# A gated cross-attention and feed-forward block: another order of loads and another split of work in the opening, and the feed-forward branches exchanged

### What is the reference?

```python
def rope(x):                       # pairs of neighbouring features are rotated by cos, sin of the position
    x0, x1 = x[..., 0], x[..., 1]
    return stack((x0 * cos - x1 * sin, x1 * cos + x0 * sin))

def xattn(Q, K, V, mask):          # 16 heads of 32, causal and padded softmax
    q, k, v = rope(Q @ Wq.T), rope(K @ Wk.T), V @ Wv.T
    return softmax(where(mask & causal, q @ k.T / sqrt(32), -inf)) @ v @ Wo.T + bo

def ffn(x):                        # wg, wu, wd: int32 weights / 127
    return (silu(x @ wg.T) * (x @ wu.T)) @ wd.T

x = x + tanh(g_xattn) * xattn(layernorm(x), ctx, ctx, mask)   # x, ctx: 32 x 256 x 512 float32
x = x + tanh(g_ffn) * ffn(layernorm(x))
```

### What does the change do?

SyncE loads the first ctx, k's weight and the first x ahead of the constants, and q's weight behind them. ScalarE rounds q's weight, and VectorE splits it, in the middle of `body(-2)` instead of ahead of it; the gate's tanh and the scaling of the bias move as well. VectorE normalises x of batches 0 and 1, finishes the rotation of q of batch 0 and splits ctx of batch 1; GpSimd did this before. The statistics of batch 1 are taken in `body(-1)`, and their inverse deviation on GpSimd between the two halves of k's rotation of batch 0. The check of the feed-forward weights (`scan_piece`) moves from step 9 of a body to step 2 of the following one. In the feed-forward phase TensorE's two branches change places.

```diff
--- before.py
+++ after.py
@@ -267,10 +267,11 @@
 
         @block.sync
         def _(sp):
-            for dst, src in ((identity, ident), (cos_sb, cos), (sin_sb, sin), (causal_sb, causal)):
-                sp.dma_start(dst[:], src).then_inc(consts_loaded, 16)
-            sp.dma_start(gate[:, :], g_xattn.to_broadcast([P, 1])).then_inc(consts_loaded, 16)
-            sp.dma_start(gate_bo[:, :], bo.to_broadcast([P, D])).then_inc(consts_loaded, 16)
+            def load_consts():
+                for dst, src in ((identity, ident), (cos_sb, cos), (sin_sb, sin), (causal_sb, causal)):
+                    sp.dma_start(dst[:], src).then_inc(consts_loaded, 16)
+                sp.dma_start(gate[:, :], g_xattn.to_broadcast([P, 1])).then_inc(consts_loaded, 16)
+                sp.dma_start(gate_bo[:, :], bo.to_broadcast([P, D])).then_inc(consts_loaded, 16)
 
             def load_weight(n):
                 if n >= 2:
@@ -356,9 +357,10 @@
                 store_x2(b + -1)
                 load_ctx(b + 3)
 
+            load_ctx(Batch(0))
             load_weight(0)
-            load_ctx(Batch(0))
             load_x(Batch(0))
+            load_consts()
             load_weight(1)
             load_weight(2)
             load_weight(3)
@@ -426,19 +428,25 @@
                                             ALU.subtract).then_inc(out_split, 1)
 
             def body(b):
-                for t in range(TT):
-                    normalise(b + 2, t)
+                if b.row >= 0:
+                    for t in range(TT):
+                        normalise(b + 2, t)
                 rope("k", b + 1, 0)
+                if b.row == -1:
+                    inverse_std(b + 2)
                 rope("k", b + 1, 1)
                 split_out(b + -1, 2)
-                rope("q", b + 1, 0)
+                if b.row >= 0:
+                    rope("q", b + 1, 0)
                 split_out(b + -1, 3)
-                rope("q", b + 1, 1)
+                if b.row >= 0:
+                    rope("q", b + 1, 1)
                 residual(b + -1)
-                if not (b + 2).is_first:
+                if b.row >= 0:
                     split_ctx(b + 2)
                 split_out(b, 0)
-                inverse_std(b + 3)
+                if b.row > -2:
+                    inverse_std(b + 3)
                 split_out(b, 1)
 
             split_ctx(Batch(0))
@@ -452,8 +460,9 @@
 
         @block.scalar
         def _(act):
-            act.wait_ge(consts_loaded, 16 * CONSTS)
-            nc.scalar.activation(gate[:, :], gate[:, :], ACT.Tanh).then_inc(gate_ready, 1)
+            def gate_tanh():
+                act.wait_ge(consts_loaded, 16 * CONSTS)
+                nc.scalar.activation(gate[:, :], gate[:, :], ACT.Tanh).then_inc(gate_ready, 1)
 
             def round_weight(n):
                 name = list(weights)[n]
@@ -544,6 +553,8 @@
                         copy_v(b + 1, (s - 6) // 2)
                     if s in (6, 9):
                         round_x(b + 2, (s - 6) // 3)
+                    if b.row == -2 and s == 9:
+                        round_weight(1)
                     if s in (1, 5):
                         round_out(b + -1, 2 + s // 4)
                     if s in (12, 14):
@@ -561,7 +572,7 @@
                                      ACT.Copy).then_inc(passage.x_rounded, 1)
 
             round_weight(0)
-            round_weight(1)
+            gate_tanh()
             body(Batch(-2))
             round_weight(2)
             body(Batch(-1))
@@ -571,8 +582,16 @@
 
         @block.vector
         def _(dve):
-            dve.wait_ge(gate_ready, 1)
-            nc.vector.tensor_scalar(gate_bo[:, :], gate_bo[:, :], gate[:, 0:1], None, ALU.mult).then_inc(gate_bo_ready, 2)
+            def scale_bo():
+                dve.wait_ge(gate_ready, 1)
+                nc.vector.tensor_scalar(gate_bo[:, :], gate_bo[:, :], gate[:, 0:1], None, ALU.mult).then_inc(gate_bo_ready, 2)
+
+            def normalise(b):
+
+                dve.wait_ge(rstd_ready, b.count(1, 1))
+                for t in range(TT):
+                    nc.vector.tensor_scalar(x_raw[:, t, :], x_raw[:, t, :], moments[:, t, 0:1], rstd[:, t:t + 1],
+                                            ALU.subtract, ALU.mult).then_inc(xn_ready, 1)
 
             def split_weight(n):
                 name = list(weights)[n]
@@ -620,12 +639,31 @@
                 if b.exists:
                     rope_product(rope_sin, name, b, u, sin_sb[:, :, :]).then_inc(rope_read[name], 1)
 
+            def finish_rope(name, b, u):
+
+                dve.wait_ge(rope_read[name], b.count(2, u + 1))
+                nc.vector.tensor_tensor(rope_sum[:, u, :, :], rope_sum[:, u, :, :], rope_sin[:, u, ::-1, :],
+                                        ALU.add).then_inc(rope_added[name], 1)
+                dve.wait_ge(rope_added[name], b.count(4, 2 * u + 1))
+                nc.vector.tensor_copy(t_hi[name][:, :, u, :], rope_sum[:, u, :, :]).then_inc(rope_added[name], 1)
+                dve.wait_ge(rope_added[name], b.count(4, 2 * u + 2))
+                nc.vector.tensor_tensor(t_lo[name][:, :, u, :], rope_sum[:, u, :, :], t_hi[name][:, :, u, :].bitcast(F32),
+                                        ALU.subtract).then_inc(rope_split[name], 1)
+
             def round_ctx(b):
                 if b.exists:
 
                     dve.wait_ge(projected["v"], b.count(TT, 0))
                     dve.wait_ge(ctx_loaded, b.count(16, 16))
                     nc.vector.tensor_copy(ctx_hi[:, :, :], ctx_raw[:, :, :]).then_inc(ctx_rounded, 1)
+
+            def split_ctx(b):
+
+
+                dve.wait_ge(projected["v"], b.count(TT, 0))
+                dve.wait_ge(ctx_rounded, b.count(1, 1))
+                nc.vector.tensor_tensor(ctx_lo[:, :, :], ctx_raw[:, :, :], ctx_hi[:, :, :].bitcast(F32),
+                                        ALU.subtract).then_inc(ctx_split, 1)
 
             def padding(b):
 
@@ -737,10 +775,6 @@
 
             def body(b):
                 for s in range(H):
-                    if b.row == PIECES * HT and s == 9:
-                        mark_wide()
-                    elif 0 <= b.row < PIECES * HT and s == 9:
-                        scan_piece(b.row)
                     if b.row == B and s == 2:
                         normalise_opening()
                         flag_wide()
@@ -749,6 +783,10 @@
                             split_opening_x(u)
                     mask_scores(b, s)
                     copy_probt(*b.head(s - 2))
+                    if s == 2 and 1 <= b.row <= PIECES * HT:
+                        scan_piece(b.row - 1)
+                    if s == 2 and b.row == PIECES * HT + 1:
+                        mark_wide()
                     if s % HG == 0:
                         scale_out(*b.group(s // HG - 2))
                     if s % HG == 1:
@@ -759,36 +797,52 @@
                     if s == 3:
                         rope_cos("q", b + 1, 0)
                         rope_sine("q", b + 1, 0)
+                        if b.row == -1:
+                            finish_rope("q", b + 1, 0)
                     if s == 4:
                         padding(b + 1)
                     if s == 5:
                         rope_cos("q", b + 1, 1)
                         rope_sine("q", b + 1, 1)
+                        if b.row == -1:
+                            finish_rope("q", b + 1, 1)
                     if s in (7, 10):
                         split_x(b + 2, (s - 7) // 3)
+                    if b.row == -2 and s == 10:
+                        split_weight(1)
+                        scale_bo()
                     if s in (7, 14):
                         build_mask(b + 1, s // 14)
                     if s == 8 and not (b + 2).is_first:
                         round_ctx(b + 2)
+                        if b.row == -1:
+                            split_ctx(b + 2)
                     if s in (11, 12):
                         add_residual(b + -1, s - 11)
-                        statistics(b + 3, s - 11)
+                        if b.row > -2:
+                            statistics(b + 3, s - 11)
+                    if b.row == -1 and s == 0:
+                        for t in range(TT):
+                            statistics(b + 2, t)
+                        variance(b + 2)
+                    if b.row == -1 and s == 4:
+                        normalise(b + 2)
                     if s == 13:
-                        variance(b + 3)
+                        if b.row > -2:
+                            variance(b + 3)
                         if b.row == B - 1:
                             opening_statistics()
                     if s == 15:
                         rope_cos("k", b + 2, 0)
                         rope_sine("k", b + 2, 0)
 
-            dve.wait_ge(consts_loaded, 16 * CONSTS)
             first = Batch(0)
             round_ctx(first)
             for t in range(TT):
                 statistics(first, t)
             variance(first)
```

(6 more changed lines are left out.)

### What does the profiler show before the change?

How to read it: one execution, slowest core, us unless ns; L and a number is a source line. 1 busy time by engine, 2 the same in 40 slices (tenths; PEclk the granted TensorE clock), 3 DMA queues, 4 the chain that set the end, 5 groups by cost and what they waited for, 6 DMA issues and landing times. The chain is left out here.

```text
span 2391.2 us, 51062 instructions
## 1 busy us (share of the span) xinstructions
PE 2317.6 (97%) x17666; PEld 2081.4 (87%) x17666; DVE 1469.2 (61%) x4653; ACT 1142.4 (48%) x3795; POOL 852.1 (36%) x839
## 2 busy tenths in 40 slices
PE   4999999999999999999978999999999999999999
PEld 4888888888888888888858999999999999999998
DVE  3677776776767767667647555555555555555554
ACT  2666666666666666666664222222222222222222
POOL 5667667676676676766620000000000000000000
PEclk9999999999999999999998999999999999999999
DMA  5888888988888888887754010000000001100100
GB/s 157 153 163 153 162 158 149 162 154 158 161 150 161 151 160 161 141 153 143 126 103 137 19 36 36 20 35 36 36 19 36 36 19 36 36 32 23 36 36 19
DMA packets 100290, 230.84 MB, mean 97 GB/s; under 512 B 16832, under 2 KB 21440, under 8 KB 99520
## 3 DMA queue, kind: packets, MB, share of 16 engines
q1 hardware_dynamic: 100032, 227.54, 47.2%
HBM read 94.31 MB, written 32.51 MB: 53 GB/s over the span
## 5 line engine op out<-in xcount | busy, mean ns | idle before, releaser
L1103 ACT ACTIVATE th<-gu_ps 128x256 f32<-128x256 f32 x384 | 148.2, 386 | 771.6 <-PE gu_ps L1255 771.6
L473 ACT ACTIVATE prob<-prob,neg_max 128x128 f32<-128x128 f32 (+1 forms) x1024 | 452.6, 446 | 32.7 <-DVE neg_max L654 32.4
L1182 DVE SCALAR_TENSOR_TENSOR silu<-th,gu_ps 128x256 f32<-128x256 f32 x384 | 161.8, 421 | 490.7 <-ACT th L1103 490.6
L1087 POOL TENSOR_TENSOR ffn_rstd<-ffn_var_eps,ffn_minus_half 128x2 f32<-128x2 f32 x31 | 21.4, 689 | 1064.5 <-DVE ffn_var_eps L1164 1064.5
L488 ACT ACTIVATE probt<-probt_ps 128x384 f32<-128x384 f32 x384 | 188.8, 492 | 346.2 <-PE probt_ps L921 343.8
L654 DVE CUSTOM_DVE_ANT_0 prob<-score_ps,mask_sb 128x128 f32<-128x128 f32 (+1 forms) x1024 | 319.4, 349 | 20.6 <-PE score_ps L906 19.4
L1267 PE MATMUL down_ps<-ffn_hi,hid_lo 128*128 128x512 f32 x768 | 304.3, 396 | 0.0
L1267 PE MATMUL down_ps<-ffn_hi,hid_hi 128*128 128x512 f32 x768 | 302.4, 394 | 0.9 <-DVE hid_lo L1195 0.9
L921 PE MATMUL probt_ps<-identity,prob 128*128 128x128 f32 x1536 | 261.8, 280 | 8.0 <-ACT probt L488 5.2
L1255 PE MATMUL gu_ps<-xnt_hi,ffn_hi 128*128 128x256 f32 x1536 | 250.7, 285 | 5.3 <-issue 5.3
L1255 PE MATMUL gu_ps<-xnt_lo,ffn_hi 128*128 128x256 f32 x1536 | 247.3, 283 | 3.8 <-issue 3.8
(11 more groups left out here) (113 smaller groups left out, 5692.4 us busy)
## 6 DMA issues: line engine op xcount, KB each, us to landing
k_stack<-kt_hi SPq DMA_DIRECT2D x256, 128.0 KB, 4.6
q_stack<-qt_hi SPq DMA_DIRECT2D x256, 128.0 KB, 6.1
w_stage<-in_ctx_t SPq DMA_DIRECT2D x32, 512.0 KB, 5.8
w_stage<-in_x SPq DMA_DIRECT2D x32, 512.0 KB, 6.9
k_stack<-kt_lo SPq DMA_DIRECT2D x128, 128.0 KB, 4.6
q_stack<-qt_lo SPq DMA_DIRECT2D x128, 128.0 KB, 6.8
x_res<-in_x SPq DMA_DIRECT2D x32, 512.0 KB, 7.1
out_y<-x_res SPq DMA_DIRECT2D x32, 512.0 KB, 2.6
```

Source lines behind the costliest of these rows:

```text
L473: last = nc.scalar.activation(prob[:, h % 4, lo:hi], prob[:, h % 4, lo:hi], ACT.Exp, bias=neg_max[:, h % 4, t:t + 1], scale=-1.0, accum_ou ...
L1087: nc.gpsimd.tensor_tensor(rstd[:, :], var_eps[:, :], minus_half[:, :], ALU.pow).then_inc(rstd_ready, 1)
L1103: nc.scalar.activation(th[:, k % 2, :], gu_ps[k % 3][:, 0:S], ACT.Tanh, scale=0.5 * DEQ).then_inc(tanh_done, 1)
L1182: nc.vector.scalar_tensor_tensor(silu2[:, k % 2, :], th[:, k % 2, :], 1.0, gu_ps[k % 3][:, 0:S], ALU.add, ALU.mult).then_inc(silu_done, 1)
```

### How fast was the old version?

| what | value |
| --- | --- |
| time, median of 3 runs | 2391.95 us (2387.97 to 2392.93) |
| profiled execution: time, span | 2392.97 us, 2391.2 us |
| TensorE (PE) busy | 2317.6 us, 97% |
| VectorE (DVE) busy | 1469.2 us, 61% |
| ScalarE (ACT) busy | 1142.4 us, 48% |
| GpSimd (POOL) busy | 852.1 us, 36% |
| TensorE busy in 0 to 20, 20 to 60, 60 to 80 us | 0.00, 26.77, 18.21 us |
| TensorE busy in 200 to 900 us | 693.93 us |
| TensorE busy in 1250 to 1270 us | 10.94 us |
| VectorE's check of a piece of the weights, each of 24 | 940 ns |

### What happened to the run time?

The kernel now needs 0.89% less time.

The changed kernel takes 2369.68 us (median of 4 runs, 2368.74 to 2371.96) against 2391.97 us before in the same comparison (2387.97 to 2392.93). The ratio is 0.9911, interval 0.9894 to 0.9929: 22.3 us less, faster by 0.7 to 1.1%. The profiled execution took 2370.19 us.

A forecast was written before the change was run, and what follows sets the result against it. TensorE was taken to bound the kernel nearly everywhere, so only its idle stretches, the opening and the passage into the second phase, could shrink: 2391.95 - 14 - 4 + 1 = about 2375 us, range 2367 to 2384 us.

The forecast's parts named there:

- the opening: Start of the kernel, up to the first score: TensorE's idle time there shortened, minus 14 us in the sum.
- the check: Check of the feed-forward weights, moved from step 9 to step 2: paid in VectorE's slack, cost nothing.
- the passage: TensorE's way into the second phase: narrow branch first, reached without a jump, 4 us taken back; jump at end costs at most 1 us.
- The first transpose: Opening, TensorE: first transpose at 14 us instead of 24.65 us, 10.5 us earlier, by normalising on VectorE and earlier loads.
- the 4 to 5 us of the forecast: Opening: with ctx, k's weight and x loaded first, statistics and inverse deviation come some 4 to 5 us earlier.
- The first score: End of the opening, TensorE: first score near 48 us instead of 62.14 us, minus 14 us.
- TensorE's wait ahead of k's second projection: Opening: 4.95 us wait for the second ctx's low part falls to about 2 us, with VectorE rotating q and splitting ctx.
- q's copies: Opening: q's stacked copies, which the first score awaits, leave some 14 us earlier.
- strongest counter-case: Attention: check just ahead of q's rotation delays masking 0.9 us in each of 24 batches, making 2397 us; slower given 0.03.
- the 1 us of the forecast: End of the kernel: the jump over the other branch, moved there, costs at most 1 us before the last store.

### Why was the prediction right or wrong?

**The main cause.** The change gained 22.3 us (2369.7 against 2392.0 us, ratio 0.9911) by three things. The opening gave about 9 us: with only the changes of the opening the kernel took 2380.2 us against 2389.5 us, 9.3 us less. The place of the check of the weights gave some 5 us: moving it on top of that opening took the kernel from 2380.2 to 2375.4 us, 4.8 us less. The order of the branches gave some 5 to 6 us: exchanging them on top of that opening, with the check in its old place, took it from 2380.2 to 2374.6 us, 5.6 us less. These times come from one comparison, and the parts add up to 19.7 us. The changed kernel was measured in another one, so the 2.6 us that are left can't be placed; against its time there, the kernel with the check put back took 4.9 us more, and the one with the branches put back 5.7 us more. The single traces show more, 6.7 us for the check and 7.2 us for the branches.

**The total.** 2375 us with 2367 to 2384 us was forecast, and 2369.68 us measured. The range held, but the opening was sized too large (14 us for about 9), the check too small (nothing for some 5) and the passage a little too small (3 us net for 5 to 6). That the sum came within 5.3 us is in part luck: the errors of the parts cancelled.

**The first transpose, 10.5 us earlier: right.** It moved from 24.65 to 14.14 us, since k's weight, ctx and x were loaded first and VectorE normalised two tiles in 1.00 us where GpSimd took 5.78 us. That normalisation began 5.7 us earlier (12.99 against 18.72 us), a little more than the 4 to 5 us of the forecast.

**The first score, forecast 14 us earlier: too large.** It came 9.2 us earlier in the changed kernel's trace (52.94 against 62.14 us) and 10.4 to 12.2 us earlier in seven other traces of kernels with this opening or a slight variant of it. The forecast took TensorE's wait ahead of k's second projection as falling from 4.95 to 2 us, and q's copies as leaving 14 us earlier. The wait fell to 2.81 us. The copies are the term that failed most: their first was issued 11.0 us earlier (42.36 against 53.33 us), and their last landed 9.2 us earlier (52.85 against 62.05 us). q was split at 38.39 us, but in SyncE's order a load of x stood ahead of the copies and waited for TensorE's transposes.

TensorE had a new wait too. The work moved to VectorE formed a line there: rotation of q, padding, then x of batch 1, at which TensorE arrived 3.31 us too early, and the granted clock was 0.50 from 34.4 to 41.2 us. The Trainium skill, "TensorE: Matmul & The Clock Gate", Part 1, says that a monitor sets the clock by how busy TensorE has recently been; the trace agrees, the fall comes within an idle stretch. In the kernel before, the two chains had ended together: TensorE ended its projection at 62.06 us. With x normalised ahead of that line, the clock stayed at full and k's projection began at 43.3 us instead of 46.1 us, yet the first score came only at 50.80 us, held by q's copies, which landed at 50.71 us. With q's copies issued earlier they landed at 49.86 us, and it was TensorE that came last, 51.73 us. With both, the first score came at 49.94 us, but VectorE then stood 5.90 us for a load that had been pushed back, and the kernel gained 19.2 us in all, no more than without these edits. So three chains (TensorE's projections, q's copies, the next x) end within some 2 to 3 us of each other; the forecast named the first two, took both as 14 us earlier, and left out what the new order on VectorE and SyncE adds to them.

**The check of the weights, forecast 0: wrong.** The prediction took its 0.94 us as hidden in VectorE's slack wherever it stands, and gave as its strongest counter-case that it would cost at its new place. It was the old place that cost. There it followed the cast of ctx, which takes 0.69 us alone and up to 2.8 us when GpSimd's addition of the residual starts first: in 18 of 23 batches the cast ended 0.54 to 0.56 us after that addition, and in three more 0.56 us after the GpSimd instruction ahead of it. The Trainium skill, "SBUF — State Buffer", Who interferes with whom, says that the two engines share one pair of ports, that a cast can need it, and that whoever comes first holds it for the whole instruction. The trace agrees in both directions: in the two batches in which the cast came first and GpSimd was free, it took 0.69 us, and the addition 2.88 and 2.92 instead of 2.39 us. Behind cast and check stands the masking of scores, for which TensorE waits: what the two take together beyond 3.04 us, that is a cast beyond 2.1 us, was lost nearly one for one. With the check put back and made twice as long, what a cast took beyond 1.27 us was lost, batches 1 to 24 lost 26.6 us, and the kernel took 2392.6 us against 2374.6 us with the single check put back. At its new place the check isn't behind that cast, and batch after batch takes 36.9 us.

**The passage, forecast 4 us gained and up to 1 us lost at the end: the mechanism right, the size too small.** A jump over the branch that isn't wanted stood ahead of the second phase. Idle time of 5.29 us ahead of the first matmul became 2.79 us, and a stall of 3.77 us behind four matmuls vanished; with the half clock behind them that is 7.2 us from the end of attention to the end of the kernel. That pair of traces is the extreme: over all nine the means differ by 4.8 us, and the times by 5.6 and 5.7 us. The forecast counted the stall and left out both the first wait and the clock. The Trainium skill, "Runtime: NRT & Kernel Launch", Instruction fetch mechanics, says that fetching runs on sequentially and that a taken branch outside its window has to wait for a fetch; the traces agree in that the branch instruction takes 3.36 to 3.77 us wherever it is taken, in all nine, and 0.08 to 0.09 us where it isn't, and in that both waits go with the jump and come back with it (5.29 and 3.47 us). They don't show the fetch itself. Only 2.5 us of the taken branch were lost ahead of the first matmul, as TensorE waits there for the rounding of the first weights anyway. The price of the jump isn't fixed: with the opening changed alone the waits were 4.97 and 1.79 us. At the end the jump costs 0.6 us, within the 1 us of the forecast, as the last matmuls and stores are under way meanwhile.

**What stays open.** The changed kernel's trace gives back 1.5 us in the last batches of attention, the other seven traces between -0.1 and 1.5 us. The mean granted clock of the last 50 us of attention was 0.93 before and 0.87 after; whether this is the cause was not tested. A few batches lose 0.3 to 0.9 us that their cast doesn't explain, some of them with the check moved. Why the stall of 3.77 us comes only behind four matmuls is not shown either. The opening alone took less in its profiled execution (2375.65 us) than in its median (2380.2 us), so a single trace of it is good to some 4 us only. The kernel before ran from 2386.67 to 2397.28 us in that comparison, so the split of the gain into its parts is good to a few us.

### What carries over to other kernels?

Slack of an engine isn't one number: before an instruction is called hidden, look at the longest time that the instruction ahead of it on the same engine takes in the trace, not at its mean, and put it elsewhere. When work is moved onto a faster engine to start earlier, follow every chain that ends at the same event, with the new line on that engine and the transfers that wait in the same queue, since the gain stops at the chain that then comes last. Of two branches, the one that runs goes first where the engine has no time to wait, and a wait on TensorE is counted with the half clock that can follow it.

### What did the runs show of the hardware that was not expected?

- VectorE's cast (128x1024, 0.69 us alone) and GpSimd's addition (128x1024, 2.39 us) hardly overlap: the cast ends 0.55 us after GpSimd's instruction, or lengthens it by 0.45 to 0.53 us.
- A taken branch on TensorE, over the whole program of a phase, stood 3.36 to 3.77 us in nine traces; one not taken 0.08 to 0.09 us.
- A stall came four matmuls (each with its weight load) into the code behind a jump, not only at the jump: 3.77, 3.47 and 1.79 us in three traces, with 5.29, 5.29 and 4.97 us ahead of the first matmul.
- In the opening, with waits of 3.3 us on TensorE the granted clock fell to 0.50, for 3.4 to 6.8 us in six traces. With a wait of 2.62 us it didn't, in the kernel with x normalised earlier, but with q's copies moved as well the mean clock of 39 to 41 us was 0.54 behind a wait of 2.34 us: the length of the wait alone doesn't tell.
